# Two 512-column drives of a scan unit made into one 1024-column operation over two PSUM banks

## The chip, the cores and the metric

The kernel runs on one core of a Trainium2 chip. The metric is the device time of one execution in microseconds (us); the median of three runs is given, and less is better. Four engines matter here: TensorE (PE), VectorE (DVE), ScalarE (ACT) and GpSimd (POOL), with SyncE (SP) issuing the DMAs. Each runs its own list of instructions in order, and they wait for one another on semaphores.

## The reference, cut to what matters

The program is a convolution block with three state-space scans (levels 1, 2 and 3), then attention, then a small network, over 8 images. The change lies in the scans. Per image, level and direction:

```python
dA = jnp.exp(delta[..., None] * A)
dBx = delta[..., None] * Bs[:, :, None, :] * xt[..., None]

def step(h, inp):
    da, dbx, c = inp
    h = h * da + dbx
    return (h, jnp.einsum('bdn,bn->bd', h, c))
```

There are 256 channels, 16 states for each channel, and a sequence of 1024 places in level 1, 256 in level 2 and 64 in level 3.

## The kernel before, in words

A hardware loop goes over the 8 images, one after the other, and each pass ends before the next begins. Inside it the scans come first, then output convolution, attention and network.

The scans of an image are 96 *units*, numbered u. Units 0 to 63 are level 1: four groups (two directions by two halves of 128 channels) of 16 units, one for each state. A level 1 unit is 128 channels by 1024 places, cut into two *steps* t of 512 columns, because one matmul fills one PSUM bank of 512 columns. Units 64 to 95 are levels 2 and 3 with one step each. `STEP_AT[u]` is the first step of unit u, so it is 2u in level 1.

What a unit goes through:

- PE, `b_row` (line 679): a matmul with a selector spreads row n of B over 128 partitions, into one bank of a ring of four (`ring`, banks 4 to 7). One matmul for each step.
- DVE, `drive` (line 1344): multiplies that bank in place by `DU` (delta times x). One operation for each step.
- ACT, `decays` (line 1097): exp(delta times A) for the whole unit, into one of two buffers.
- DVE, `scan` (line 1364): the recurrence over 512 columns. The second step of a unit starts from the last column of the first.
- POOL (line 1662): multiplies the 1024 scanned columns by C, into one of three buffers; the C row comes by DMA (`load_c`, line 596).
- PE, `sum_states` (line 704): adds that product to an accumulator in banks 0 and 1 (four matmul records for each unit; line 699 opens the sum at the first unit of a group).

The order on DVE is written out by hand. Before, it is drive(0), drive(1), and then scan(t), drive(t + 2) for every t, with an occasional operation between the first scan of a unit and the drive behind it: `remainder` (line 1311) at units 15 and 23, `normalize` (line 1388) at units 37, 39, 41, 43 in level 1.

PE's order: in the turn of unit u it issues the B rows of unit u + 1, then `sum_states(u - 2)`, and then whatever piece of other work that turn has: 2x2 convolutions (line 647, turns 1 to 6 and 8 to 11), `project` (line 654, turn 13), `spread_dt` (line 658, turns 18, 27 and 50), `centre` and `variance` (lines 724, 725, 734, turns 35 to 42). As PE works in order, a B row can't pass any of these. The B row of step t waits until step t - 4 has been scanned, since it overwrites that step's bank.

ACT and POOL carry pieces of the next group's softplus between their unit work (lines 1082, 1084 on ACT; 1629, 1632, 1634 on POOL); the first drive of a group waits for the last of them. ACT also applies the gate function once an image, at unit 45 (line 1012, with loads of its function table).

Of the kernel before, what the change touches and what calls it, by code (L numbers as in the profile page):

```python
# [23 lines left out]
ALU = mybir.AluOpType  # L24
# [7 lines left out]
BANK = 512  # L32
B = 8
C, CT = 512, 4
D, DT = 256, 2
L1, L2, L3 = 1024, 256, 64
N_STATE, R_DT = 16, 8
# [59 lines left out]
class Group:  # L97
# [15 lines left out]
GROUPS = [  # L113
    Group(0, 1, 1, 0, 0, BANK, LOW, 0, 0),
    Group(1, 1, 1, 0, 1, BANK, LOW + L1, L1, 0),
    Group(2, 1, 2, 1, 0, BANK, LOW + 2 * L1, 0, L1),
    Group(3, 1, 2, 1, 1, BANK, LOW, L1, L1),
    Group(4, 2, 2, None, None, L2, 2 * L3, 2 * L1 + 2 * L3, 2 * L1 + L3),
    Group(5, 3, 3, None, None, L3, 0, 2 * L1, 2 * L1),
]  # L120
NG = len(GROUPS)
N_UNITS = NG * N_STATE
STEPS = [(_u, _i) for _u in range(N_UNITS) for _i in range(GROUPS[_u // N_STATE].steps)]
N_STEPS = len(STEPS)
STEP_AT = [0]
# [30 lines left out]
CENTRE_BANK, VAR_BANK, RING_BANK = 2, 3, 4  # L156
# [15 lines left out]
def build(nc, t):  # L172
    with ExitStack() as ctx:
# [5 lines left out]
        def signal(name, per_image):  # L179
            signals.append(Signal(ctx.enter_context(nc.semaphore(name)), per_image))  # L180
            return signals[-1]
# [42 lines left out]
        def region(at, shape, dt=F32):  # L224
            n = 1
            for s in shape:
                n *= s
            words = n // 2 if dt == BF16 else n
            taken[0] = max(taken[0], at + words)
            assert at + words <= MAIN or at >= MAIN  # L230
            a = scans[:, at - MAIN:at - MAIN + words] if at >= MAIN else arena[:, at:at + words]
            if dt != F32:
                a = a.bitcast(dt)
            if len(shape) == 2:
                a = a.rearrange("p (a b) -> p a b", a=shape[0])
            elif len(shape) == 3:
                a = a.rearrange("p (a b c) -> p a b c", a=shape[0], b=shape[1])
            return a
# [17 lines left out]
        DU = region(4096, [DCOLS])  # L256
# [44 lines left out]
        ps = ctx.enter_context(nc.psum_tensor("ps", [P, 8, BANK], F32))  # L301
        psum = ps[:].rearrange("p a b -> p (a b)")
# [39 lines left out]
        b_rows = signal("b_rows", N_STEPS)  # L342
        decay = signal("decay", DECAYS[N_UNITS])
        driven = signal("driven", N_STEPS)
        scanned = signal("scanned", N_STEPS)
# [48 lines left out]

        def ring(t):

            return ps[:, RING_BANK + t % 4, :]

        def halved(v, n):
            return v.rearrange("p (h n) -> p h n", n=n)  # L400

        def chunk(t):

            u, i = STEPS[t]
            c = 1 - i if GROUPS[u // N_STATE].d else i
            return slice(BANK * c, BANK * c + BANK)
# [173 lines left out]
        with nc.Fori(0, B) as b:  # L580
            with nc.Block() as block:
# [43 lines left out]
                def _(pe):  # L625
# [40 lines left out]
                    def b_row(t):  # L666
                        u, i = STEPS[t]
                        g, n = GROUPS[u // N_STATE], u % N_STATE
                        if n == 0 and i == 0 and g.index != 1 and g.index != 3 and g.index != 5:
                            part = {0: 0, 2: 1, 4: 2}[g.index]  # L670
                            pe.wait_ge(*low_done[part](1))
                            pe.wait_ge(*low_act(2 * part + 1))
                        if t < 4:
                            pe.wait_ge(*z_act(t + 1))
                        else:
                            pe.wait_ge(*scanned(t - 3))
                        if g.level == 1:
                            cs = chunk(t)
                            mm = pe.matmul(ring(t), sel[:, n, :], SPL[0:96, g.x_col + cs.start:g.x_col + cs.stop], start=True, stop=True)  # L679
                        else:  # L680
                            row = SPL[0:96, g.x_col:g.x_col + g.n].unsqueeze(1).broadcast_to((96, DT, g.n))
                            mm = pe.matmul(halved(ring(t)[:, 0:DT * g.n], g.n), sel[:, n, :], row, start=True, stop=True)
                        mm.then_inc(b_rows.sem, 1)
# [70 lines left out]
                    for u in range(N_UNITS):  # L754
                        while ahead < min(STEP_AT[u + 1] + 2, N_STEPS):
                            b_row(ahead)
                            ahead += 1
# [545 lines left out]
                def _(dve):  # L1303

                    def remainder(part):
                        src, cs, spl = X_PARTS[part]
                        dve.wait_ge(*hi_act(part + 1))
                        dve.wait_ge(*xc_act(part + 1))
                        if part:
                            dve.wait_ge(*low_done[part - 1](1))  # L1310
                        nc.vector.tensor_tensor(SPLR[0:96, cs], src[0:96, :], SPL[0:96, spl], ALU.subtract).then_inc(rest_dve.sem, 1)
# [23 lines left out]
                    def drive(t):  # L1335
                        u, i = STEPS[t]
                        g, n = GROUPS[u // N_STATE], u % N_STATE
                        dve.wait_ge(*b_rows(t + 1))
                        if n == 0 and i == 0 and g.index < 5:
                            k = ITEM_OF[g.index]  # L1340
                            dve.wait_ge(*(sp_pool(5 * k) if k else sp_dve(5)))
                        if g.level == 1:
                            row, at = ring(t), g.col + chunk(t).start
                            nc.vector.tensor_tensor(row, DU[:, at:at + BANK], row, ALU.mult).then_inc(driven.sem, 1)  # L1344
                        else:
                            row = ring(t)[:, 0:DT * g.n]
                            nc.vector.tensor_tensor(row, DU[:, g.col:g.col + DT * g.n], row, ALU.mult).then_inc(driven.sem, 1)

                    def scan(t):
                        u, i = STEPS[t]  # L1350
                        g, n = GROUPS[u // N_STATE], u % N_STATE
                        dve.wait_ge(*driven(t + 1))
                        if i == 0:
                            dve.wait_ge(*decay(DECAYS[u + 1]))
                            if u >= 3:
                                dve.wait_ge(*weighed(u - 2))
                        h = H[:, u % 3, :]
                        if g.level == 1:
                            cs, w, start = chunk(t), slice(None, None, -1 if g.d else 1), 0.0
                            if i == 1:  # L1360
                                dve.wait_ge(*scanned(t))
                                edge = BANK if g.d else BANK - 1
                                start = h[:, edge:edge + 1]
                            ins = nc.vector.tensor_tensor_scan(h[:, cs][:, w], DECAY[:, u % 2, cs][:, w], ring(t)[:, w], start, ALU.mult, ALU.add)  # L1364
                        else:
                            for d in range(DIRS):
                                w = slice(None, None, -1 if d else 1)
                                for half in range(DT):
                                    at, cs = g.n * (DT * d + half), slice(g.n * half, g.n * half + g.n)
                                    ins = nc.vector.tensor_tensor_scan(h[:, at:at + g.n][:, w], DECAY[:, u % 2, cs][:, w], ring(t)[:, cs][:, w],  # L1370
                                                                       0.0, ALU.mult, ALU.add)
                        ins.then_inc(scanned.sem, 1)
# [48 lines left out]
                    first_softplus()  # L1421
                    first_low()
                    drive(0)
                    drive(1)
                    for t in range(N_STEPS):
                        u, i = STEPS[t]
                        scan(t)
                        if i == 0:
                            if u == 15:
                                remainder(1)  # L1430
                            elif u == N_STATE + 7:
                                remainder(2)
                            for m, norm in enumerate(NORMS[:-1]):
                                if u == norm[4] + (2 if norm[0] == 1 else 4):
                                    normalize(m)
                        if t + 2 < N_STEPS:
                            drive(t + 2)
                    add_directions(2)
                    for h in range(DT):
# [337 lines left out]
```

## Time and profile before

| | |
|---|---|
| median of 3 runs | 6269.99 us (6260.96 to 6272.57) |
| the profiled execution's own time | 6269.39 us |
| its span, first to last instruction | 6267.7 us |
| mean granted TensorE clock | 0.967 of full speed |
| PE busy | 5485.6 us, 88% |
| DVE busy | 4428.2 us, 71% |
| POOL busy | 3158.7 us, 50% |
| ACT busy | 2531.8 us, 40% |

The shares are means over very different stages. An image takes about 772 us: level 1 runs from 134 to 367 us of the span in the first one, levels 2 and 3 to about 445 us, and the rest is attention and network. The change touches level 1 alone, so it is read from that stage.

### The profile page before, as it was taken

The numbers are of one execution on the slowest core, as the hardware profiler recorded it, in microseconds if no ns is written. First come the engines' busy times: TensorE is split into PE (matmuls) and PEld (weight loads), VectorE is DVE, ScalarE is ACT, GpSimd is POOL, SyncE is SP. The second block draws the span as 40 slices with busy tenths as digits, with TensorE's granted clock in tenths as the row PEclk, the third lists the DMA queues.
The fourth block names the chain that finished last, engine by engine and source line by source line (L and its number), as shares of the span: only waits on it lengthen the run. The fifth ranks groups of instructions, "written<-read, shape, count | busy, mean of one in ns | idle before, by whom it ended". The sixth has DMA issues, their size and how long they took to land. (4 is left out here: it accounts for less than half of the span.)

```text
span 6267.7 us, 51912 instructions
## 1 busy us (share of the span) xinstructions
PE 5485.6 (88%) x17760; PEld 2535.7 (40%) x17760; DVE 4428.2 (71%) x5786; ACT 2531.8 (40%) x3396; POOL 3158.7 (50%) x1524
## 2 busy tenths in 40 slices
PE   6879988799888998789987899878998789977899
PEld 3333443344434344343443434334443344433444
DVE  2985659856598665976659675696656967579675
ACT  2533335333453333533345333453334534344342
POOL 0863518635285442854438443383534835358352
PEclk9999999999999999999999999999999999999999
DMA  3420024200241002410024100240003400034001
GB/s 129 145 84 0 1 89 144 74 0 6 96 142 64 1 27 84 143 54 0 27 93 147 41 0 27 104 146 30 1 27 112 155 14 1 27 123 147 11 1 41
DMA packets 101754, 401.01 MB, mean 64 GB/s; under 512 B 11464, under 2 KB 12512, under 8 KB 96864
## 3 DMA queue, kind: packets, MB, share of 16 engines
q1 hardware_dynamic: 101440, 397.20, 18.0%
q8 instruction: 151, 2.47, 0.2%
q14 instruction: 163, 1.34, 0.1%
HBM read 379.16 MB, written 17.99 MB: 63 GB/s over the span
## 5 line engine op out<-in xcount | busy, mean ns | idle before, releaser
L1662 POOL TENSOR_TENSOR arena<-arena 128x1024 f32<-128x1024 f32 x512 | 1205.3, 2359 | 1214.9 <-DVE arena L1364 1051.6
L1702 POOL TENSOR_TENSOR arena<-arena 128x1024 f32<-128x1024 f32 x448 | 1079.0, 2408 | 1153.9 <-ACT arena L1285 1098.9
L1364 DVE TENSOR_TENSOR_SCAN arena<-arena,ps 128x512 f32<-128x512 f32 x1024 | 1266.4, 1237 | 0.2
L704 PE MATMUL ps<-arena,ident 128*128 128x512 f32 x2048 | 991.0, 604 | 18.2 <-POOL arena L1662 18.2
L1097 ACT ACTIVATE arena<-arena,vecs 128x1024 f32<-128x1024 f32 x512 | 587.3, 1147 | 640.7 <-DVE arena L1364 637.5
L1285 ACT ACTIVATE arena<-ps 128x1024 f32<-128x1024 f32 x512 | 519.4, 1024 | 665.8 <-PE ps L891 648.0
L1521 DVE TENSOR_REDUCE maxima<-ps 128x1 f32<-128x1024 f32 x512 | 607.6, 1220 | 245.2 <-PE ps L868 240.7
L1344 DVE TENSOR_TENSOR ps<-arena,ps 128x512 f32<-128x512 f32 x1024 | 687.4, 672 | 34.0 <-PE ps L679 30.8
L679 PE MATMUL ps<-scans,sel 96*128 96x512 bf16 x1024 | 378.2, 400 | 362.0 <-DVE arena L1364 335.9
L889 PE MATMUL ps<-qk_parts 128*128 128x512 f32 x2048 | 621.5, 426 | 24.7 <-DVE arena L1534 14.8
L704 PEld LDWEIGHTS ps<-arena,ident 128*128 128x128 f32 x2048 | 391.2, 194 | 330.2 <-issue 266.6
L901 PE MATMUL ps<-arena 128*64 128x512 f32 x2048 | 522.5, 611 | 0.0
L889 PEld LDWEIGHTS ps<-qk_parts 128*128 128x128 f32 x2048 | 350.0, 191 | 381.3 <-issue 197.0
L1667 POOL TENSOR_TENSOR arena<-arena 128x1024 f32<-128x1024 f32 (+1 forms) x256 | 393.1, 1543 | 168.6 <-DVE arena L1370 112.1
L858 PE MATMUL ps<-arena,wqkv 128*128 128x512 f32 x1024 | 462.4, 598 | 5.5 <-ACT arena L1252 5.5
L1370 DVE TENSOR_TENSOR_SCAN arena<-arena,ps 128x64 f32<-128x64 f32 (+1 forms) x1024 | 411.9, 464 | 35.2 <-ACT arena L1100 23.7
L707 PE MATMUL ps<-arena,ident 128*128 128x128 f32 (+1 forms) x1024 | 340.1, 456 | 86.2 <-POOL arena L1667 83.8
L679 PEld LDWEIGHTS ps<-scans,sel 96*128 96x128 bf16 x1024 | 100.0, 100 | 731.3 <-DVE arena L1364 661.0
L1539 DVE RECIPROCAL arena<-ps 128x512 f32<-128x512 f32 x64 | 214.9, 3357 | 234.6 <-PE ps L909 234.6
L1509 DVE SCALAR_TENSOR_TENSOR qk_parts<-ps,vecs,qk_parts 64x1024 fp32r<-64x1024 f32 x128 | 164.3, 1284 | 285.3 <-ACT qk_parts L1267 283.2
L1267 ACT ACTIVATE qk_parts<-ps,vecs 64x1024 fp32r<-64x1024 f32 x128 | 142.0, 1109 | 487.7 <-PE ps L858 486.1
L858 PEld LDWEIGHTS ps<-arena,wqkv 128*128 128x128 f32 x1024 | 189.3, 193 | 245.9 <-issue 233.8
(169 smaller groups left out, 7448.0 us busy)
## 6 DMA issues: line engine op xcount, KB each, us to landing
arena<-c_rows SPq DMA_DIRECT2D x552, 512.0 KB, 3.6
arena<-in_x SPq DMA_DIRECT2D x34, 1024.0 KB, 8.7
arena<-in_fc SPq DMA_DIRECT2D x8, 2048.0 KB, 13.3
out<-arena SPq DMA_DIRECT2D x32, 512.0 KB, 2.8
arena<-in_proj SPq DMA_DIRECT2D x9, 1024.0 KB, 4.8
scans<-in_c SPq DMA_DIRECT2D x8, 1024.0 KB, 5.6
arena<-in_c SPq DMA_DIRECT2D x8, 1024.0 KB, 8.4
arena<-in_fc SPq DMA_DIRECT2D x1, 4096.0 KB
```

The costliest lines, as they stand in the source:

```text
L679: mm = pe.matmul(ring(t), sel[:, n, :], SPL[0:96, g.x_col + cs.start:g.x_col + cs.stop], start=True, stop=True)
L704: mm = pe.matmul(out, ident[:], HC[:, u % 3, BANK * k:BANK * k + BANK], start=False, stop=n == N_STATE - 1)
L858: mm = pe.matmul(ps[:, bank + j, :], wqkv[:, ct, P * h:P * h + P], TN[:, ct, cs], start=ct == 0, stop=ct == CT - 1)
L889: pe.matmul(ps[:, bank + j, :], k, q[:, cs], start=part == 0, stop=False)
L901: mm = pe.matmul(ps[64 * j:64 * j + 64, 6, :], V[:, kt, HD * h:HD * h + HD], PR[:, i % 4, cs], start=kt == 0, stop=kt == KT - 1)
L1097: nc.scalar.activation(DECAY[:, u % 2, :], DELTA[:, g.col:g.col + L1], ACT.Exp, scale=vecs[:, a:a + 1]).then_inc(decay.sem, 1)
L1285: nc.scalar.activation(PR[:, i % 4, :], double_bank(("scores", h, kt), slice(0, P)), ACT.Exp, scale=SCALE)\
L1344: nc.vector.tensor_tensor(row, DU[:, at:at + BANK], row, ALU.mult).then_inc(driven.sem, 1)
L1364: ins = nc.vector.tensor_tensor_scan(h[:, cs][:, w], DECAY[:, u % 2, cs][:, w], ring(t)[:, w], start, ALU.mult, ALU.add)
L1521: nc.vector.tensor_reduce(maxima[:, e, 2 * (qt // 4), qt % 4:qt % 4 + 1], double_bank(("smax", h, qt), slice(0, P)), AX_X, ALU.max)\
L1662: ins = nc.gpsimd.tensor_tensor(HC[:, u % 3, :], H[:, u % 3, :], CB[:, j % 3, :], ALU.mult)
L1702: nc.gpsimd.tensor_tensor(sums, PR[:, 0, :] if kt == 1 else sums, PR[:, i % 4, :], ALU.add).then_inc(den_pool.sem, 1)
```

## The change

In level 1 the two steps of a unit get neighbouring banks (banks 4 and 5 for even units, 6 and 7 for odd ones), in the order of the columns. The drive of a unit is one operation of 1024 columns over both. It waits for both B rows, and it raises its semaphore by 2. DVE's order in level 1 becomes: scan of the first step of unit u, drive of the whole of unit u + 1, scan of the second step of unit u, scan of the first step of unit u + 1, and so on. Both B rows of a unit now wait until all of the unit before the last one has been scanned (`scanned(STEP_AT[u - 1])`); before, the first of them waited for one step less. At the change to level 2 the waits of two B rows are adapted to the new banks. Levels 2 and 3 keep their order.

```diff
         def ring(t):
 
+            u, i = STEPS[t]
+            if GROUPS[u // N_STATE].level == 1:
+                return ps[:, RING_BANK + 2 * (u % 2) + chunk(t).start // BANK, :]
             return ps[:, RING_BANK + t % 4, :]
+
+        def ring_pair(u):
+
+            at = BANK * (RING_BANK + 2 * (u % 2))
+            return psum[:, at:at + L1]
...
-                            pe.wait_ge(*scanned(t - 3))
+                            pe.wait_ge(*scanned(STEP_AT[u - 1] if g.level == 1 else t - 2 if t == 4 * DT * N_STATE or t == 4 * DT * N_STATE + 2 else t - 3))
...
                     def drive(t):
                         u, i = STEPS[t]
                         g, n = GROUPS[u // N_STATE], u % N_STATE
-                        dve.wait_ge(*b_rows(t + 1))
+                        dve.wait_ge(*b_rows(STEP_AT[u + 1]))
...
                         if g.level == 1:
-                            row, at = ring(t), g.col + chunk(t).start
-                            nc.vector.tensor_tensor(row, DU[:, at:at + BANK], row, ALU.mult).then_inc(driven.sem, 1)
+                            row = ring_pair(u)
+                            nc.vector.tensor_tensor(row, DU[:, g.col:g.col + L1], row, ALU.mult).then_inc(driven.sem, 2)
...
                     drive(0)
-                    drive(1)
                     for t in range(N_STEPS):
                         u, i = STEPS[t]
                         scan(t)
...
-                        if t + 2 < N_STEPS:
+                        if u < 4 * N_STATE - 1:
+                            if i == 0:
+                                drive(STEP_AT[u + 1])
+                        elif t + 2 < N_STEPS:
                             drive(t + 2)
```

## Rows read from the trace of the kernel before

**Rows 1.** First image's level 1: us; busy (count) of PE, PEld, DVE, ACT, POOL; PEclk, DMA.

```profile
134.00:367.00 233.00, 186.49 (x541) 84.23 (x540) 228.90 (x268) 126.21 (x144) 192.54 (x85) 0.98 0.40 140
```

**Rows 2.** Groups of DVE instructions there: count | busy us, mean ns | idle before, releaser.

```profile
L1364 DVE TENSOR_TENSOR_SCAN arena<-arena,ps 128x512 f32<-128x512 f32 x128 | 158.2, 1236 | 0.0
L1344 DVE TENSOR_TENSOR ps<-arena,ps 128x512 f32<-128x512 f32 x128 | 85.8, 671 | 4.0 <-PE ps L679 4.0
```

**Rows 3.** Timeline of DVE over an undisturbed unit: start us, us, engine, instruction.

```profile
352.93 0.66 DVE L1344 TENSOR_TENSOR ps<-arena,ps 128x512 f32<-128x512 f32 x1
...
353.51 1.20 DVE L1364 TENSOR_TENSOR_SCAN arena<-arena,ps 128x512 f32<-128x512 f32 x1
...
354.64 0.66 DVE L1344 TENSOR_TENSOR ps<-arena,ps 128x512 f32<-128x512 f32 x1
...
355.22 1.26 DVE L1364 TENSOR_TENSOR_SCAN arena<-arena,ps 128x512 f32<-128x512 f32 x1
...
356.41 0.66 DVE L1344 TENSOR_TENSOR ps<-arena,ps 128x512 f32<-128x512 f32 x1
```

**Rows 4.** Timeline of ACT and PE just behind it.

```profile
356.52 1.15 ACT L1097 ACTIVATE arena<-arena,vecs 128x1024 f32<-128x1024 f32 x1 [2.33 <-DVE arena L1364]
...
356.54 0.39 PE L679 MATMUL ps<-scans,sel 96*128 96x512 bf16 x1 [1.15 <-DVE arena L1364]
...
358.48 0.38 PE L679 MATMUL ps<-scans,sel 96*128 96x512 bf16 x1
```

**Rows 5.** Timeline of DVE in level 3: a drive of 128 columns.

```profile
422.63 0.27 DVE L1347 TENSOR_TENSOR ps<-arena,ps 128x128 f32<-128x128 f32 x1
422.81 0.81 DVE L1370 TENSOR_TENSOR_SCAN arena<-arena,ps 128x64 f32<-128x64 f32 x4
```

**Rows 6.** Timeline of DVE and PE around `project` and `remainder`, units 13 to 16.

```profile
182.73 3.60 PE L654 MATMUL ps<-arena,xw 128*104 128x512 f32 x8
...
190.64 1.22 DVE L1311 TENSOR_TENSOR scans<-ps,scans 96x1024 f32<-96x1024 f32 x1 [0.47 <-issue]
191.78 0.68 DVE L1344 TENSOR_TENSOR ps<-arena,ps 128x512 f32<-128x512 f32 x1
```

**Rows 7.** Waits in that stretch: who waited, us in total, times, longest.

```profile
DVE ps L1344 <- PE ps L679: 4.0, 6, 1.0
```

**Rows 8.** Timeline around unit 20: the gating scan, PE's pair of B rows, the late drive.

```profile
202.82 1.27 DVE L1364 TENSOR_TENSOR_SCAN arena<-arena,ps 128x512 f32<-128x512 f32 x1
...
206.33 0.60 PE L679 MATMUL ps<-scans,sel 96*128 96x512 bf16 x2
...
206.76 0.70 DVE L1344 TENSOR_TENSOR ps<-arena,ps 128x512 f32<-128x512 f32 x1 [0.96 <-PE ps L679]
```

**Rows 9.** Timeline of an image's start: PE's first four rows, the first two drives.

```profile
133.62 1.89 PE L679 MATMUL ps<-scans,sel 96*128 96x512 bf16 x4 [3.10 <-DVE scans L1316]
...
134.27 1.29 DVE L1344 TENSOR_TENSOR ps<-arena,ps 128x512 f32<-128x512 f32 x2 [0.70 <-PE ps L679]
```

**Rows 10.** Timeline of POOL and DVE before unit 32, the first of a group.

```profile
247.32 2.34 POOL L1634 TENSOR_TENSOR arena<-arena 128x1024 f32<-128x1024 f32 x1
...
249.76 0.69 DVE L1344 TENSOR_TENSOR ps<-arena,ps 128x512 f32<-128x512 f32 x1 [0.77 <-PE ps L679]
```

**Rows 11.** Timeline of units 36 to 38: gating scan, B rows, `normalize`.

```profile
264.29 1.27 DVE L1364 TENSOR_TENSOR_SCAN arena<-arena,ps 128x512 f32<-128x512 f32 x1
...
266.19 0.60 PE L679 MATMUL ps<-scans,sel 96*128 96x512 bf16 x2
...
270.82 0.88 DVE L1388 SCALAR_TENSOR_TENSOR arena<-ps,vecs,scans 128x256 f32<-128x256 f32 x2
```

**Rows 12.** Timeline: ACT behind the gate functions, DVE's unit 47, POOL entering level 2.

```profile
305.98 2.39 ACT L1097 ACTIVATE arena<-arena,vecs 128x1024 f32<-128x1024 f32 x2
...
307.63 1.21 DVE L1364 TENSOR_TENSOR_SCAN arena<-arena,ps 128x512 f32<-128x512 f32 x1
...
375.06 9.41 POOL L1667 TENSOR_TENSOR arena<-arena 128x1024 f32<-128x1024 f32 x4 [5.65 <-DMA arena<-c_rows]
```

## The prediction

> **What bounds the kernel now.** The page first: the busy shares are means over stages, so I went to the stretch of level 1 in one image. There DVE is busy for 228.9 of 233 us, PE for 186.5, POOL for 192.5, ACT for 126.2 [rows 1]. DVE's 256 scans and drives are nearly all of it, and its only waits of weight are 4.0 us before drives, for PE's B rows [rows 2, 7]. So DVE sets the time of level 1; the reader should see how thin the margin over PE and POOL is. What DVE saves here shortens the image, as does what it waits adds to it; the 8 images are alike and don't overlap.
>
> Then the timeline, for the real price of an operation. Ends overlap the next start by 0.08 to 0.09 us, so I count from start to start. A unit's four operations take 0.58 + 1.13 + 0.58 + 1.19 = 3.48 us [rows 3]. The same spot shows PE's position: the scan that ends a unit ends at 356.48; call this the *gate* of the unit two later. PE's second B row of that unit starts at 356.54, 0.06 behind the gate. The first B row of the next unit goes out at 358.48, once `sum_states` is through; its own gate is a period of 3.48 after the last, at 359.96, so it is 1.48 ahead [rows 3, 4].
>
> **The price of the pair.** The trace has no drive of 1024 columns. A drive of 128 columns costs 0.18 from start to start, one of 512 costs 0.58 [rows 3, 5]: 0.40 us for 384 columns, 1.04 ns a column, and about 0.05 fixed. So 1024 columns are 1.115, and the pair saves 0.048 us against 2 x 0.582. Bounds: `remainder`, also 1024 columns with one source in PSUM, takes 190.64 to 191.78, 1.14, which saves 0.024 [rows 6]; by durations, 2 x 0.671 less 1.22, it is 0.122 [rows 2, 6]. I take 0.048, because it comes from the same kind of drive followed by a scan, and a duration includes an end that the next operation hides.
>
> The row says 0.05 us saved for an operation dropped. The Trainium skill ("Perfetto Trace Analysis", section Optimizing Scalar/DVE Operations) gives about 125 ns of fixed overhead for a DVE operation on PSUM and advises grouping when the engine is saturated; 512 pairs would then save an estimated 64 us before any wait. [...] No row here has that 125 ns from start to start.
>
> **What moves.** I measure from the gate. Before, DVE still has to do one drive, a scan (together 0.58 + 1.13), and then wants the first B row of the new unit, 1.63 after the gate; the second is wanted at about 3.4. After, that first drive is already done. One scan remains, and the pair drive wants *both* rows 1.13 - 0.08 = 1.05 after the gate. PE sends them at 0.06 and, one row later, 0.28. In unit 20 PE's pair starts at 206.33 and the drive starts at 206.76, so a drive can start 0.43 to 0.41 behind its row [rows 8]; the pair is ready at 0.28 + 0.41 = 0.69. In an ordinary unit there is 0.36 us to spare: no wait. The same chain says what happens where PE is late. The unit's scans come earlier against the gate (the first at 1.05 + 1.115 + 1.19 = 3.35 instead of 3.98), of which 0.05 is saving and 0.58 is lead given up: whatever chain starts at the gate and is late already is now late by 0.58 more on DVE's order.
>
> A PE-late unit in terms: 0.58 of lead; 0.22 because the drive waits for the second row too; 0.22 because the first row of the unit before no longer goes out ahead, and pushes PE's following work back; less 0.04 to 0.07, as behind the late row come one pair and a scan instead of drive, scan, drive. That is 0.95.
>
> Per image, going through the six waits [rows 7], in us:
>
> - Start (0.70 now): the pair waits for the second row, and these rows run 0.43 apart (1.89 for four) [rows 9]. Less the saving on two units: +0.32.
> - Units 4, 20 and 52 (the first sits behind convolutions and an opening sum, the others behind `spread_dt` and an opening sum; with unit 15 four of the six waits, 4.0 less 0.70 and 0.77, so 2.5 in all): 3 x 0.95, less roundings, 2.83. In unit 20 the gate is at 204.09, PE is 2.24 behind it and now at 2.46, and the pair starts at 3.09 instead of 1.05 [rows 8].
> - Units 14 and 15: `project` takes PE 3.60 [rows 6]; the drive waits about 1 us more, but DVE then waits for `remainder` anyhow (0.47), through ACT from that same `project`. What counts is the chain from the gate: 0.58 + 0.22, less savings, +0.72.
> - Units 25 to 32: the 0.77 is not PE but POOL, whose last softplus product ends at 249.66 just before the drive at 249.76 [rows 10]. The row shows no idle time before that product, and the timeline none for seven units before it, back to one released by a gate. All savings of these units are lost and the lead too: +0.54.
>
> Places without a wait now:
>
> - Units 36 to 38: the gate is at 265.56 and PE's pair 0.63 behind it, hidden today [rows 11]. With 0.22 and no slack beyond 0.42 that is a wait of about 0.45; `normalize` then waits about 0.57 where it waited 0.16, as its chain over PE and ACT hangs on the same gate: +0.72.
> - Unit 47: the gate functions hold ACT; the decay, the first of the two at 305.98, ends at about 307.15, 0.48 before its scan at 307.63. The scan comes 0.63 earlier against the gate and a signal takes 0.06 [rows 4, 12]: with rounding +0.24.
> - Entry of level 2: POOL waits 5.65 for a C row queued behind loads of the next input, which start from a POOL product of a gated unit [rows 12]. DVE waits for that chain, so the lead is lost here too: +0.55.
>
> Sum of losses: 0.32 + 2.83 + 0.72 + 0.54 + 0.72 + 0.24 + 0.55 = 5.92. Savings: 42 ordinary units x 0.048 = 2.02, and 0.06 in units 5 to 7, where PE's convolutions already fill nearly the whole period: 2.08. Decays (1.15 for each unit, started at the gate [rows 4]) and C products have over a microsecond to spare elsewhere and cost nothing; if POOL had none, each unit would wait as 25 to 32 do. Net +3.84 an image, +30.7 for 8. The profiled execution took 6269.4, giving 6300.1; the median shown is 0.6 above it. I predict **6300**.
>
> **Rivals.**
>
> 1. *Only the saving shows* (faster). PE's row pair never becomes late: the chains that I take as starting at the gate hang on PE's own backlog and keep their absolute time. Then 64 x 0.048 x 8 = 24.6 us less: 6245. For it: 4.0 us of waits in 233 is little, and ordinary units have slack [rows 1, 7]. Against: the second row starts at the gate in the ordinary unit, which pins PE there each time [rows 4]. It decides if the mean loss over the nine places (three of them in one term) is under 2.08/9 = 0.23 instead of 5.92/9 = 0.66.
> 2. *The pair saves 0.122* (about level). 48 pairs outside the bound stretches x 0.074 x 8 = 28 us back: 6272. For: durations [rows 2]. Against: starts [rows 3, 5]. By the skill's 125 ns, on that page as above, an estimate gives the same level, and as 0.05 is what starts show, the trace disagrees.
> 3. *Every unit waits*. The slack of 0.36 is eaten (rows further apart, as the 0.43 at the start [rows 9], plus a slower handover); 0.1 a unit is 42 x 0.1 x 8 = 34 us more: 6334. Against: two rows in 0.60 in units 20 and 37 [rows 8, 11].
>
> **How the numbers follow.** Forecast 0.72, rival 1 0.08, rival 2 0.13, rival 3 0.07. With the pair at 0.024 the sum is 9 us higher; with the second 0.22 absent at the late places it is about 12 lower; further `normalize` waits of 0.3 at three units would add 7. The forecast's own range is 6282 to 6320. The range takes in rival 2 and part of the rest: 6262 to 6322. Under 0.2% (12.5 us) can't be told from no change. Faster: rival 1 and a little of 2, 0.10. Same: most of rival 2 and the low edge, 0.15. Slower: 0.75.
>
> **What would show it.** Pair drives: 512 of 1024 columns, 1.20 to 1.22 long, 1.11 to 1.14 to the next start. In an undisturbed unit both B rows behind the gate, 0.06 and 0.28, no wait, and 3.43 for the unit. Waits of DVE for line 679 in the first level 1: from 4.0 to about 9 us, at units 0, 4, 15, 20, 32, 37, 52, nowhere new but 37, perhaps 29. Level 1 longer by about 3.3 us, the rest of an image by 0.5. I am wrong if the late waits grow by less than 0.3 each, if the pair takes under 1.06 from start to start, or if ordinary units wait.

## The result, and the profile of the changed kernel

The changed kernel takes 6328.9 us (median of 4 runs, 6320.31 to 6331.55), beside 6269.5 for the kernel before. The ratio is 1.0095, with a 95% interval of 1.0077 to 1.0112: slower by 59 us. The forecast was 6300, so the direction is right, the forecast change is about half of what came, and the time lies 7 us above the range.

The profiled execution took 6329.95, with a span of 6328.3, which is 60.6 more than before. I marked in both timelines the first and last scan of level 1, the last scan of level 3 and the last softmax reduction. Sums over the 8 images, in us:

| stage | before | after | change | forecast |
|---|---|---|---|---|
| level 1 | 1852.9 | 1888.1 | +35.2 | +23.7 |
| levels 2 and 3 | 616.0 | 625.6 | +9.6 | +4.4 |
| attention | 2319.3 | 2335.2 | +15.9 | 0 |
| network | 637.7 | 637.7 | 0 | 0 |
| start of the next image, 7 times | 658.4 | 661.8 | +3.4 | +2.6 |
| before the first scan of all | 135.6 | 132.1 | -3.5 | 0 |

The forecast column is the prediction's terms for each image times 8, the start's 0.32 taken out of its 3.29 for level 1. More than half of the miss, 16 of 30, lies in attention, which the change does not touch.

The page's groups of the changed kernel (count | busy us, mean ns | idle before, releaser) answer to the two of [rows 2]:

```profile
L1372 DVE TENSOR_TENSOR_SCAN arena<-arena,ps 128x512 f32<-128x512 f32 x1024 | 1220.9, 1232 | 1.6 <-issue 1.3
...
L1352 DVE TENSOR_TENSOR ps<-arena,ps 128x1024 f32<-128x1024 f32 x512 | 620.4, 1212 | 95.1 <-PE ps L687 81.4
```

In the first image's level 1, the same groups and the list of waits:

```profile
L1372 DVE TENSOR_TENSOR_SCAN arena<-arena,ps 128x512 f32<-128x512 f32 x128 | 152.6, 1232 | 0.3 <-issue 0.2
...
L1352 DVE TENSOR_TENSOR ps<-arena,ps 128x1024 f32<-128x1024 f32 x64 | 77.6, 1212 | 11.8 <-PE ps L687 10.1 <-POOL arena L1644 1.3
```

```profile
DVE ps L1352 <- PE ps L687: 10.1, 7, 2.3
...
DVE ps L1352 <- POOL arena L1644: 1.3, 1, 1.3
```

There are 64 pairs of 1212 ns in place of 128 drives, and their waits for PE's rows grew from 4.0 us in six places to 10.1 in seven. The timeline of DVE over an undisturbed unit, and PE beside it, answer to [rows 3, 4]:

```profile
356.01 1.20 DVE L1352 TENSOR_TENSOR ps<-arena,ps 128x1024 f32<-128x1024 f32 x1
...
357.13 2.38 DVE L1372 TENSOR_TENSOR_SCAN arena<-arena,ps 128x512 f32<-128x512 f32 x2
...
359.43 1.20 DVE L1352 TENSOR_TENSOR ps<-arena,ps 128x1024 f32<-128x1024 f32 x1
```

```profile
358.45 0.61 PE L687 MATMUL ps<-scans,sel 96*128 96x512 bf16 x2 [1.09 <-DVE arena L1372]
...
358.90 1.88 PE L712 MATMUL ps<-arena,ident 128*128 128x512 f32 x4
```

A unit takes 3.42 from pair to pair and nothing waits; PE's two rows go out together behind the gate. Where PE is late, as in unit 20, the answer to [rows 8] is:

```profile
202.38 2.38 DVE L1372 TENSOR_TENSOR_SCAN arena<-arena,ps 128x512 f32<-128x512 f32 x2
...
206.18 0.60 PE L687 MATMUL ps<-scans,sel 96*128 96x512 bf16 x2
...
206.89 1.23 DVE L1352 TENSOR_TENSOR ps<-arena,ps 128x1024 f32<-128x1024 f32 x1 [2.13 <-PE ps L687]
```

The gate, the first of the two scans, ends at 203.66. PE's rows start 2.52 behind it (forecast 2.46), the pair 3.23 behind it (forecast 3.09). The wait was 0.96 and is 2.13.

What the forecast had no term for shows at the start of an image and at the entry of level 2. The timeline of PE in the changed kernel:

```profile
129.72 1.89 PE L687 MATMUL ps<-scans,sel 96*128 96x512 bf16 x4 [3.10 <-DVE scans L1324]
...
135.69 1.04 PE L687 MATMUL ps<-scans,sel 96*128 96x512 bf16 x2 [4.08 <-DVE arena L1372]
...
136.52 2.77 PE L655 MATMUL ps<-arena,scans 128*128 128x256 f32 x6
...
139.30 1.03 PE L687 MATMUL ps<-scans,sel 96*128 96x512 bf16 x2
```

Both new rows of unit 2 now wait for the whole of unit 0, so PE stands idle for 4.08 us, and two rows then take 1.04, where two take 0.60 in unit 20. But the pause did not start the low clock. It was at half already when the four rows above ran, and it is at half there in the kernel before too, where the six convolution records also take 2.77:

```profile
139.04 2.77 PE L647 MATMUL ps<-arena,scans 128*128 128x256 f32 x6
```

What is new in the first image is how long that lasts. Windows of the stretch at half clock in the first image before the change, in the first image after it, and in the third image before the change (the columns are stretch and length; busy us and count of PE, PEld, DVE, ACT, POOL; granted clock, DMA share, GB/s):

```profile
131.70:141.70 10.00, 5.56 (x13) 2.71 (x13) 9.23 (x11) 4.75 (x5) 2.36 (x1) 0.50 0.01 2
```

```profile
127.90:141.40 13.50, 7.58 (x16) 3.71 (x17) 12.08 (x11) 6.75 (x7) 4.37 (x2) 0.50 0.12 40
```

```profile
1674.50:1688.00 13.50, 8.38 (x17) 4.00 (x18) 12.70 (x16) 7.51 (x8) 4.68 (x2) 0.50 0.13 40
```

So the half clock lasts at least 13.5 us after the change, in each of the 8 images, and about 10 in the first image before it. The kernel before has the long form too, in its third image, with pauses of only 1.36 and 1.16 us. Unit 4 of that image takes 5.07 instead of the 3.85 of the first. Windows of three stretches of the first image, before and then after: the start of level 1, the entry of level 2, and attention.

```profile
135.60:146.20 10.60, 8.16 (x20) 4.38 (x21) 10.60 (x13) 3.87 (x4) 5.24 (x3) 0.71 0.20 68
...
366.90:382.20 15.30, 9.42 (x20) 3.76 (x19) 11.77 (x22) 4.71 (x10) 9.39 (x5) 0.89 0.59 217
...
443.90:733.60 289.70, 272.53 (x963) 113.89 (x964) 187.41 (x190) 104.68 (x116) 120.09 (x54) 0.98 0.01 4
```

```profile
132.10:142.70 10.60, 7.00 (x15) 3.84 (x16) 10.42 (x9) 3.25 (x3) 4.71 (x2) 0.56 0.16 51
...
368.10:384.60 16.50, 10.77 (x21) 4.40 (x22) 11.76 (x22) 4.71 (x10) 9.41 (x6) 0.79 0.58 212
...
446.20:739.50 293.30, 276.06 (x964) 115.24 (x964) 187.61 (x191) 104.77 (x116) 120.29 (x54) 0.96 0.01 4
```

The granted clock is lower in all three: 0.56 instead of 0.71, 0.79 instead of 0.89, 0.96 instead of 0.98. In attention the instructions are the same, PE is busy for 3.5 us more with them, and the stage is 3.6 longer. The same windows over all 8 images add up to 2197.6 us of PE's busy time after and 2181.5 before, 16.1 more, which is the whole change of the stage. Over the span the clock fell from 0.967 to 0.962.

### The profile page after: what moved, and what is told of

It is laid out like the page before. It is cut to its first block and busy times, and to the rows that moved or that the text cites. A ratio compares the mean times of both kernels' runs of the same rounds, so it can differ in the third digit from the quotient of the medians.

```text
span 6328.3 us, 51880 instructions
## 1 busy us (share of the span) xinstructions
PE 5508.1 (87%) x17760; PEld 2532.2 (40%) x17760; DVE 4403.4 (70%) x5274; ACT 2533.5 (40%) x3396; POOL 3161.2 (50%) x1524
## 5 line engine op out<-in xcount | busy, mean ns | idle before, releaser
L1372 DVE TENSOR_TENSOR_SCAN arena<-arena,ps 128x512 f32<-128x512 f32 x1024 | 1220.9, 1232 | 1.6 <-issue 1.3
L1352 DVE TENSOR_TENSOR ps<-arena,ps 128x1024 f32<-128x1024 f32 x512 | 620.4, 1212 | 95.1 <-PE ps L687 81.4
L687 PE MATMUL ps<-scans,sel 96*128 96x512 bf16 x1024 | 324.4, 401 | 413.2 <-DVE arena L1372 384.7
L1378 DVE TENSOR_TENSOR_SCAN arena<-arena,ps 128x64 f32<-128x64 f32 (+1 forms) x1024 | 411.9, 465 | 40.3 <-ACT arena L1108 23.7
L687 PEld LDWEIGHTS ps<-scans,sel 96*128 96x128 bf16 x1024 | 65.1, 99 | 749.1 <-DVE arena L1372 681.1
```

Of the source, the lines that this page charges most:

```text
L1352: nc.vector.tensor_tensor(row, DU[:, g.col:g.col + L1], row, ALU.mult).then_inc(driven.sem, 2)
```

## The experiments

Two theories stood for the extra 30 us. *Lead*: the late places cost more than I forecast. *Clock*: the late places cost about what I forecast, and PE spends more time at 1.2 GHz, at the start of an image, at the entry of level 2 and in attention. Diffs are against the changed kernel unless the text says otherwise. "Unit u takes" means from the start of its predecessor's first scan to that of its own, in the first image.

### The price of the pair, and the first row's lead

`order_alone` keeps the new order, banks and waits, but makes each pair two operations again.

```diff
-                            row = ring_pair(u)
-                            nc.vector.tensor_tensor(row, DU[:, g.col:g.col + L1], row, ALU.mult).then_inc(driven.sem, 2)
+                            for s in (t, t + 1):
+                                row, at = ring(s), g.col + chunk(s).start
+                                nc.vector.tensor_tensor(row, DU[:, at:at + BANK], row, ALU.mult).then_inc(driven.sem, 1)
```

> The changed kernel with its new order and waits, but the drive of a unit is two operations of 512 columns again, one behind the other. Lead theory (the loss comes from where the drives stand, the merged operation itself saves a little): the losses stay and the saving of about 0.06 us a unit goes, so 6345 to 6360 us, about 25 slower than the changed kernel, and the order alone costs some 85 us against the kernel before. Rival (an operation over two banks is itself dear, or hinders PE's writes): undoing it gives the time back, 6270 to 6300 us.

Measured 6342.45 (6341.4 to 6343.46), ratio 1.0116 [1.0099, 1.0133]: slower than the changed kernel, a little less so than expected, and the rival (6270 to 6300) is out. Its group on the page:

```profile
L1353 DVE TENSOR_TENSOR ps<-arena,ps 128x512 f32<-128x512 f32 x1024 | 650.9, 680 | 80.1 <-PE ps L687 72.0 <-POOL arena L1645 7.9
```

An ordinary unit takes 3.48 here, as before the change, and 3.41 with the pair: the pair saves 0.067 (forecast 0.048). In all it is worth 13.5 us of the 34 that 512 times 0.067 would be. In front of some waits nothing is kept: units 14 to 16 together take 13.74 us with two drives and 13.90 with the pair. The order and the waits alone cost about 72 us against before.

`first_row_early` lets the first B row of a unit out one scan earlier, as the kernel before did.

```diff
+        def bank_free(t):
+            u, i = STEPS[t]
+            same = [s for s in (STEP_AT[u - 2], STEP_AT[u - 2] + 1) if chunk(s) == chunk(t)]
+            return same[0] + 1
...
-                            pe.wait_ge(*scanned(STEP_AT[u - 1] if g.level == 1 else ...))
+                            pe.wait_ge(*scanned(bank_free(t) if g.level == 1 else ...))
```

> The changed kernel, but the first B row of a unit waits only for the step whose bank it overwrites, as before the change. Lead theory: PE's following work moves forward by 0.22 us in front of the late units 4, 15, 20, 29, 36, 37, 52, some 1.2 us an image, so 6319 us. Clock theory (a good part of the excess over my forecast comes from PE standing idle behind the stricter waits, and a lower granted clock after it): the idle time of 4.08 us behind the first four B rows of an image is broken up, the clock is back sooner, and unit 4 waits some 1.2 us less on top, so 6305 to 6312 us. Rival (the first row's wait is of no account): 6329 us.

Measured 6318.3 (6317.58 to 6324.12), ratio 1.008 [1.0064, 1.0097]. Unit 20 takes 5.43 instead of 5.65, unit 52 5.03 instead of 5.24. That is the prediction's second 0.22, the row that no longer goes out ahead, at its size. Level 1 is 9.9 us shorter over 8 images. The time is the lead theory's 6319, and the clock theory's 6305 to 6312 did not come. The pause of 4.08 us is indeed gone (1.78 and 1.70 are left), but the clock is not back sooner: it is at half from 131.5 to 145.0, and unit 4 takes 5.75 against 5.80. So the pause of 4.08 us is not needed for the long stretch at half clock. Most of the slowdown is still there.

### Separate drives where PE is late

`split_at_20` has separate drives, with the old waits, in units 18, 19 and 20 alone. `split_where_late` has them in 35 units and pairs in 29; `pairs_17` keeps pairs in units 39 to 44, 48, 49 and 53 to 61. The three differ in the set; the first keeps the changed kernel's gate outside it.

```diff
+SPLIT = {...}
...
-                        dve.wait_ge(*b_rows(STEP_AT[u + 1]))
+                        dve.wait_ge(*b_rows(t + 1 if u in SPLIT else STEP_AT[u + 1]))
...
+                        if g.level == 1 and u in SPLIT:
+                            row, at = ring(t), g.col + chunk(t).start
+                            nc.vector.tensor_tensor(row, DU[:, at:at + BANK], row, ALU.mult).then_inc(driven.sem, 1)
...
-                            if i == 0:
-                                drive(STEP_AT[u + 1])
+                            if i == 0 or u + 1 in SPLIT:
+                                drive(STEP_AT[u + 1] + i)
```

> The changed kernel, but units 18 to 20 have two drives at their old places, and their first B rows the old wait. Lead theory: unit 20's wait falls from 2.13 us back to about 0.96; 0.94 us less for that place, 0.18 more for the three pairs given up, so 0.75 us an image, and level 1 236.5 instead of 237.3 us in the first image; units other than 18 to 21 unchanged. If lateness at one place is made up at the next, level 1 keeps its 237.3 us.

Measured 6314.34 in one run. Unit 20 takes 4.55, exactly as before the change, instead of 5.65; units 18, 19 and 21 take 3.46, 3.48 and 3.43. Its drive waits 0.96 again, as in [rows 8]:

```profile
206.39 0.70 DVE L1358 TENSOR_TENSOR ps<-arena,ps 128x512 f32<-128x512 f32 x1 [0.96 <-PE ps L693]
```

So the lead given up at one late unit costs 1.10, and it is local: giving it back to three units takes the whole of it away. Level 1 over 8 images is 10.5 us shorter, more than the forecast 6, of which units 18 to 20 give 8; most of the rest is at unit 4.

> The changed kernel with early first rows, and in 35 of the 64 level 1 units (0 to 8, 13 to 16, 18 to 20, 24, 27 to 29, 31, 32, 34 to 38, 45 to 47, 50 to 52, 62, 63: where PE, POOL or ACT is late behind a gate, and the unit before each) two drives of 512 columns at their old places; the other 29 keep the pair. Lead theory: no place has lost its lead, 29 units save 0.06 us each, 1.8 us an image, so about 6255 us, 0.2% faster than the kernel before. Rival (each pair costs something wherever it stands): 29 of 64 pairs leave 29/64 of the 60 us, about 6297 us.

Measured 6269.46 (6263.77 to 6276.71), ratio 1.0001 [0.9991, 1.0011]: the slowdown is gone, the rival's 6297 did not come, and nothing is gained where 6255 was forecast. Unit 15 takes 5.06 (4.28 before) and unit 32 5.02 (4.34). By unit 14 the pairs in front had saved 0.26 and unit 15 loses 0.78; between units 16 and 31 they win 0.35 and unit 32 loses 0.68. The timeline around unit 15, PE and then DVE:

```profile
179.13 1.98 PE L718 MATMUL ps<-arena,ident 128*128 128x512 f32 x4 [0.55 <-POOL arena L1683]
...
180.95 3.60 PE L668 MATMUL ps<-arena,xw 128*104 128x512 f32 x8
...
184.80 0.70 DVE L1358 TENSOR_TENSOR ps<-arena,ps 128x512 f32<-128x512 f32 x1 [1.48 <-PE ps L693]
```

PE waits 0.55 for a product of POOL and only then begins `project`, behind which the drive waits. A faster DVE gains nothing there; why it loses more than it had gained I did not follow further back than that product.

> As the kernel with two drives where something is late, but pairs now in 17 units only: 39 to 44, 48, 49 and 53 to 61. In the run before, units 15 and 32 lost what the pairs ahead of them had saved, because POOL's softplus products form a chain that reaches further back than I had split. Lead theory: with units 9 to 12 and 21 to 26 split too, nothing is lost, 17 units save 0.067 us each, 1.1 us an image, so level 1 takes 9 us less than the kernel before (1844 us for 8 images, first scan to last) and the whole about 6260 us. Rival (a pair costs its neighbours something anywhere): level 1 not under 1848 us.

Measured 6276.69 (6266.06 to 6284.92, 12 runs), ratio 1.0011 [1.0002, 1.0019]. Without the pairs in front of those two places, level 1 is 10.3 us shorter than before over 8 images (1842.6). The whole is not, and the forecast of 6260 failed: in the profiled run levels 2 and 3 gave back 4.5 us and attention 15.6. Its single runs lie 19 us apart, in the order of their mean granted clock: 0.966 in the two of 6266, 0.963 in the five of 6280 to 6285. This speaks against *lead* as the whole story: in the first image all the late places of level 1 are within 0.13 us of what they took before, and time is lost all the same in stages that were not edited.

### Work for PE in its pauses

The fills are matmuls into a bank that is free at that time; nobody reads their result. `filled_both` puts 8 ahead of the first B row of an image, 10 into the 4.08 us pause, and 16 into PE's wait at the entry of level 2, ahead of the first sum of a product there. `filled_start` has the first two alone.

```diff
+                    def fill(n):
+                        for _ in range(n):
+                            pe.matmul(ps[:, 3, :], sel[:, 0, :], sel[:, 0:4, :], start=True, stop=True)
...
+                            if t == 0:
+                                pe.wait_ge(*step_act(2))
+                                fill(8)
...
+                        if t == 4:
+                            fill(10)
...
+                            if u == 4 * N_STATE and k == 0:
+                                pe.wait_ge(*step_act(16))
+                                fill(16)
```

> The changed kernel with matmuls that nobody reads, into a free bank, where PE stands idle: 8 in front of the first B row of an image, 10 in front of the fifth, 16 in front of the wait at the entry of level 2. No useful work is added or taken. Lead theory alone: 6329 us or a little more. Clock theory: the granted clock is full again when units 2 to 4 and level 2 begin, unit 4's wait falls from 2.28 to about 1.3 us and the wait in level 2 from 2.87 to about 2.3, so 1.6 us an image, 6316 us; the attention stage may move by up to 3.5 us an image either way.

Measured 6294.48 (6287.53 to 6297.89), ratio 1.0039 [1.0025, 1.0053]: 34.4 us less than the changed kernel, with added work, and 22 less than the clock theory's own forecast. Timeline of PE at an image's start and at the entry of level 2, to set beside the changed kernel's above:

```profile
132.49 3.87 PE L676 MATMUL ps<-sel 96*128 96x512 bf16 x10
...
136.77 0.61 PE L696 MATMUL ps<-scans,sel 96*128 96x512 bf16 x2 [0.42 <-DVE arena L1384]
...
137.22 1.47 PE L655 MATMUL ps<-arena,scans 128*128 128x256 f32 x6
...
373.39 3.62 PE L676 MATMUL ps<-sel 96*128 96x512 bf16 x16
...
378.97 1.13 PE L727 MATMUL ps<-arena,ident 128*128 128x512 f32 x2 [1.96 <-POOL arena L1689]
```

Its windows over the same three stretches:

```profile
133.20:143.80 10.60, 8.69 (x27) 4.04 (x26) 10.60 (x10) 3.47 (x4) 4.83 (x3) 0.89 0.17 53
...
368.00:383.00 15.00, 12.87 (x39) 5.50 (x40) 12.62 (x22) 4.69 (x10) 8.78 (x4) 1.00 0.64 233
...
443.70:733.60 289.90, 272.68 (x964) 114.07 (x964) 187.50 (x191) 104.71 (x116) 120.17 (x54) 0.97 0.01 4
```

Two rows take 0.61 instead of 1.04, the six records of a convolution 1.47 instead of 2.77, the first sum of level 2 1.13 instead of 2.07. The granted clock of the first two stretches is 0.89 and 1.00. Unit 4 takes 4.94 instead of 5.80, units 2 and 3 take 3.41 instead of 3.61. Behind their fill, levels 2 and 3 take 606.9 over 8 images instead of 625.6.

> The changed kernel with the unread matmuls only in front of the first and the fifth B row of an image, none at the entry of level 2. Clock theory: unit 4's wait 1.4 us instead of 2.3, level 1 9.7 us shorter for 8 images as with both fills, levels 2 and 3 unchanged at about 626 us; so of the 34 us that both fills gave, about 10 are from here and the rest from level 2 and attention: 6305 to 6320 us.

Measured 6316.15 (6314.38 to 6318.97), ratio 1.0077 [1.0063, 1.0092]. Level 1 falls to 1878.0, as with all fills (1878.4), and levels 2 and 3 stay at 629.7. So each fill acts in its own stage: 10 us in level 1, and 19 to 23 in levels 2 and 3.

`before_filled` puts the same fills into the kernel before (4 in place of 10, as its pause is shorter), and `split_filled` puts those into `split_where_late`.

> The kernel before with the idle matmuls at the same three places (8 in front of the first B row, 4 in front of the fifth, 16 at the entry of level 2). It tells what the low clock at these places costs without the change. If the clock part of the 60 us is new with the change, this kernel gains less than the 34 us that the changed kernel gained by its fills: level 1 some 0.2 us an image, level 2 some 1 us, so about 6260 us, and the changed kernel with fills (6294 us) stands 34 us above it, near my lead sum of 31. If the clock costs both kernels alike, this one falls by 34 us too, to 6237 us, and the 60 us stand unexplained.

Measured 6265.84 (6258.71 to 6270.55), ratio 0.9992 [0.9983, 1.0002]. The kernel before has almost nothing to get back in level 1 (1855.3 against 1852.9). Levels 2 and 3 are 14.2 us shorter, and attention in this profiled run is 12.6 longer. In its second image unit 4 takes 5.88 us in spite of the fills, and 3.84 in the first.

> The kernel with pairs in 29 units and two drives where something is late, with the same fills as the kernel before with fills. Both theories: 29 pairs save about 0.06 us each an image, 0.3 us or more below the kernel before in level 1 as without fills (0.6 us an image there), so 5 to 14 us below the kernel before with fills; about 6250 us, faster than both original kernels.

Measured 6259.23 (6246.01 to 6262.66), ratio 0.998 [0.997, 0.9989]: 9 us above the forecast, 6.6 below the kernel before with fills.

`filled_both` and `before_filled` have about the same mean clock, 0.971 changed and 0.970 before. Between them level 1 differs by 23.1, levels 2 and 3 by 5.1, the starts by 1.9: 30.1 us, where the forecast's terms are 30.7. Attention goes 5.1 the other way, so that the spans differ by 25.0; by medians the kernels differ by 28.6. The 23.1 leans on two images of `before_filled` that take 233.4 and 232.7 in level 1: between the first images the difference is 3.4, or 27 for 8.

### Whether a delay alone disturbs the rest

`before_shift` leaves the kernel before as it is, and adds one small reduction on DVE behind the first scan of each of units 53 to 62. It only makes level 1 end later.

```diff
+        pad = sb("pad", [P, 2])
...
+                        if i == 0 and u in (53, 54, 55, 56, 57, 58, 59, 60, 61, 62):
+                            nc.vector.tensor_reduce(pad[:, 0:1], wqkv[:, 0, 0:256], AX_X, ALU.max)
```

> The kernel before with ten small reductions of 256 columns on DVE, each about 0.3 us, behind the first scans of units 53 to 62, where nothing is late: 3 us an image more, 24 us in all, and nothing else changed. If only the time of level 1 counts: 6294 us, and the attention stage takes the 289.9 us an image (from the last scan of level 3 to the last softmax reduction) that it takes before. If the attention stage's time hangs on where the stage falls against the clock's steps: it takes 293 us in some images, as in five of the eight of the changed kernel, and up to 28 us come on top.

Measured 6295.06 (6289.99 to 6297.14), ratio 1.0037 [1.0025, 1.005]. Level 1 is 24.0 us longer, levels 2 and 3 are 4.2 shorter, and attention is 10.5 longer. Its 8 images take 293.1, 291.2, 289.9, 289.6, 293.1, 289.7, 293.6 and 289.7; the kernel before takes 289.7 to 290.4 in each. The median is near the 6294 forecast for level 1's time alone, but attention does not keep its time, as that theory had it: three of the eight images take the 293 us that the other theory named. Attention can so change by 3.5 us an image with nothing altered near it.

### The versions that beat both

`pairs_17_filled` is `pairs_17` with the 16 matmuls at the entry of level 2. `filled_attention` adds 16, into bank 5, ahead of the output convolution, which opens the attention stage:

```diff
+                    pe.wait_ge(*scanned(N_STEPS))
+                    fill(16, 5)
```

> The same with 16 matmuls that nobody reads in PE's idle time at the entry of level 2, none elsewhere. Level 1 as in the kernel without them; levels 2 and 3 take 10 to 14 us less for 8 images (before: 616 us, with fills 602 us); attention may give back up to 12 us, as it did in the kernel before with fills. 6248 to 6260 us.

Measured 6252.64 (6245.86 to 6257.49), ratio 0.9974 [0.9964, 0.9984]. Timeline of PE in it, at the output convolution:

```profile
451.81 9.39 PE L822 MATMUL ps<-arena,wout 128*128 128x512 f32 x16 [5.41 <-DVE arena L1478]
```

> The kernel with 17 pairs and the fill at the entry of level 2, and 16 more unread matmuls where PE stands idle for 5.4 us between the last scan's sums and the output convolution, in front of attention. Levels 1 to 3 as without them, 1844 and 602 us for 8 images. Clock theory: the granted clock that falls to half at the output convolution stays up, that convolution (16 matmuls in 9.39 us) takes about 7 us, and attention takes 287 us an image and varies less between images: 20 us less, 6233 us. If attention's low stretches have another cause, it keeps its 289.3 to 295 us an image: 6253 us.

Measured 6234.43 (6232.9 to 6237.09), ratio 0.9947 [0.9934, 0.9961]. The same place:

```profile
443.86 6.01 PE L682 MATMUL ps<-sel 96*128 96x512 bf16 x16
...
449.70 7.03 PE L824 MATMUL ps<-arena,wout 128*128 128x512 f32 x16
```

A pause of 5.41 us had put the 16 matmuls of the convolution at 9.39 us; with it filled they take 7.03. Over 8 images attention falls from 2327.0 to 2312.9, or 14.1 us, where 20 were forecast; the whole is where it was forecast.

## Why the direction was right and the size wrong

Point by point, in the prediction's own steps:

- **The price of the pair**, 0.048: it is 0.067 from start to start, inside the bounds of 0.024 and 0.122. Durations say more, as I had argued: 2 x 680 of `order_alone` less 1212 is 148 ns, more than twice what the path gains.
- The Trainium skill ("Perfetto Trace Analysis", section Optimizing Scalar/DVE Operations) gives about 125 ns for each DVE operation on PSUM, as time that keeps the engine busy, and says that a profiled duration holds about twice that. The trace agrees with neither size: from start to start an operation dropped saves 67 ns, and by durations 148. Its advice to break operations up is for an engine that is not saturated and causes bubbles on others. DVE is saturated in level 1 here, and two drives instead of one still won 1.10 us at unit 20, where PE was late.
- **Ordinary units don't wait**: right. They take 3.41; rival 3 did not come true, and that the time is near its 6334 is chance.
- **A PE-late unit**, 0.95: it is 1.10 in units 20 and 52, and the 0.22 of the first row is there alone in `first_row_early`. What I had short is the handover: 2.52 instead of 2.46 behind the gate, and 0.71 instead of 0.63 from PE's first row to the drive.
- **Unit 4**: forecast 0.95 like the others, measured 1.95. With fills it is 1.09. The 0.86 between them is PE at 1.2 GHz, since it runs at half clock until 9.3 us behind the first scan, instead of 6.1 before the change and 2.3 with fills.
- **Units 14 to 16**: 0.72 forecast, 0.94 measured. **Units 25 to 32** behind POOL: 0.54 and 0.56. **Units 36 to 38**: 0.72 and 0.82. **Unit 47**: 0.24 and 0.24 in the first image. These chains were read rightly from the gate.
- **Entry of level 2**: 0.55. Up to the scan of DVE that waits for POOL there it is 0.59; behind it PE's matmuls cost another 0.6 an image. The timeline of PE there, before and then after:

```profile
377.45 2.07 PE L707 MATMUL ps<-arena,ident 128*128 128x512 f32 x2 [4.94 <-POOL arena L1667]
379.32 1.75 PE L701 MATMUL ps<-arena,diag 128*128 128x512 f32 x2
380.91 1.02 PE L707 MATMUL ps<-arena,ident 128*128 128x512 f32 x2
```

```profile
379.22 2.07 PE L715 MATMUL ps<-arena,ident 128*128 128x512 f32 x2 [5.51 <-POOL arena L1677]
381.08 1.91 PE L709 MATMUL ps<-arena,diag 128*128 128x512 f32 x2
382.79 1.53 PE L715 MATMUL ps<-arena,ident 128*128 128x512 f32 x2
```

The first of these sums is at half clock in both kernels. New is that the next four matmuls take 0.67 more in all: the granted clock is 0.50 from 377.1 to 383.7 us, where it was 0.50 from 377.5 to 380.8.

- **Start**: 0.32 forecast, 3.4 over seven starts is 0.49.

The step that failed is the closing sum: "Sum of losses: 0.32 + 2.83 + 0.72 + 0.54 + 0.72 + 0.24 + 0.55 = 5.92". It prices PE's work at the pace that it had in the kernel before, and puts at nothing, without a reason, what a different granted clock would cost: at unit 4 (0.86 us an image), in levels 2 and 3 (0.6) and in attention (2.0). With fills in both kernels the terms come out at 30.1 for 30.7. Part of that closeness is luck: the sum leaves attention out, and two errors of level 1 cancel, as the losses are larger than forecast (1.10 for 0.95 at three units, 0.94 for 0.72 at units 14 to 16) and the 42 savings too (0.067 for 0.048). Of the 30 us that the profiled run has beyond the forecast, level 1 and the starts hold 12, levels 2 and 3 hold 5 and attention 16, and the first start gives 3.5 back. The front rows had the hint: four rows in 1.89 at an image's start [rows 9] beside two in 0.60 in unit 20 [rows 8]. I took that 0.43 spacing as a property of the start, and priced it only there; it is the clock, at 0.50 over those rows, and it can fall elsewhere as well. "The rest of an image by 0.5" fails for the same reason: levels 2 and 3 grew by 1.2 an image and attention by 2.0. The three signs of being wrong that I named all lie in level 1, and none of them came, though the time left the range.

The fills show that the clock costs 10 us in level 1 and about 20 in levels 2 and 3 of the changed kernel, of which the kernel before had 14 already. What makes the half clock last longer at the start of level 1 stays open: `first_row_early` and the third image of the kernel before have the long stretch without the long pause. For attention it is shown that PE's busy time carries the difference in each image, and that one pause ahead of it can be filled to advantage. The stage's mean granted clock alone does not tell its time: in the second image it is 0.96 before and 0.97 after, and the stage takes 290.3 before and 293.1 after. What makes one image take 289.7, the next 291.4 and another 293.2 is not settled: the images of the changed kernel take 293.2, 293.1, 293.2, 289.6, 289.8, 293.2, 293.3 and 289.8 with the same instructions. That the shift in time decides it fits `before_shift`, but no run sets the value at will.

## What to carry to other kernels

Merging two operations saves only their fixed part, here 0.067 us, and it takes the producer's lead away at every place where the producer is late, here 1.1 us each, so count the late places before the operations. When a change moves TensorE's pauses, look at the granted clock behind each of them, price the work there at half clock as well as at full, and look beyond the stage that was edited. Pair where the drive does not wait for a late producer, and leave the rest apart: 17 pairs and two batches of unread matmuls gave 6234.4, where 64 pairs gave 6328.9 and no pair and no fill 6269.5. Most of that gain is not the pairs': the 17 alone shorten level 1 by 10 us and the whole by nothing, and no run has the fill ahead of attention in the kernel before.

## What the runs showed of the hardware

- Around the start of an image PE ran at 1.2 GHz: the granted clock was 0.50 from 131.7 to 141.7 us in the kernel before and from 127.9 to 141.4 in the changed one. There two rows took 1.04 us instead of 0.60 and six convolution records 2.77 instead of 1.47. After idle times of 4.94 and 5.51 us at the entry of level 2 two matmuls took 2.07 instead of the 1.13 with a fill. The Trainium skill ("TensorE: Matmul & The Clock Gate", Part 1) has the array at 1.2 GHz when idle and at 2.4 when busy; the trace agrees, with its factors of 1.7 to 1.9.
- Matmuls that nobody reads, put into such pauses, made the kernel faster: by 34 us in the changed kernel, and by 18 for the one batch ahead of the output convolution (6252.6 to 6234.4). In the kernel before, the three fills gave nothing clear of noise (ratio 0.9992 [0.9983, 1.0002]).
- One DVE operation may read and write 1024 columns of PSUM over two neighbouring banks, in 1.212 us; `remainder`, which only reads 1024 from there, took 1.22 in [rows 6].
- A stage of 964 matmuls with unchanged instructions took between 289.6 and 293.6 us from image to image (the changed kernel and `before_shift`); in the changed kernel PE is busy for 276.0 to 276.1 us in the five long images and for 272.3 to 272.7 in the three short ones, so its busy time carries the difference.
